# A graph network's first layer with 40 of its turns moved from TensorE to DMA, more idle products ahead of it, and its last stores on two queues

**Profile.** How to read it: one execution, slowest core, us unless ns; L and a number is a source line. 1 busy time by engine, 2 the same in 40 slices (tenths; PEclk the granted TensorE clock), 3 DMA queues, 4 the chain that set the end, 5 groups by cost and what they waited for, 6 DMA issues and landing times.

```text
span 503.6 us, 19945 instructions
## 1 busy us (share of the span) xinstructions
PE 485.2 (96%) x8042; PEld 457.8 (91%) x8042; DVE 422.7 (84%) x1081; ACT 248.5 (49%) x701; POOL 142.1 (28%) x380
## 2 busy tenths in 40 slices
PE   4789999999999999999999999999999999999996
PEld 4668887888888898999999999999999999999995
DVE  6979999999999959877777777777888888888884
ACT  1379999999999975433333333332211111111111
POOL 3522423333426400433333333332111111111110
PEclk8999999999999999999999999999999999999999
DMA  2329213020202000000000000000000200020010
GB/s 69 93 56 150 71 24 80 23 76 20 71 11 59 3 2 8 3 3 3 3 3 2 4 3 3 2 3 3 4 1 3 46 1 3 3 45 1 3 29 20
DMA packets 26488, 12.69 MB, mean 25 GB/s; under 512 B 22720, under 2 KB 25072, under 8 KB 26397
## 3 DMA queue, kind: packets, MB, share of 16 engines
q1 hardware_dynamic: 25423, 9.35, 8.9%
q0 software_dynamic: 672, 2.01, 1.5%
q10 hardware_dynamic: 302, 0.06, 0.1%
HBM read 6.28 MB, written 4.19 MB: 21 GB/s over the span
## 4 chain that ended last, share of the span: by engine, by line
PE 91%; DVE 2%; DMA 2%; ACT 2%; issue 1%; SPq 0%; POOL 0%; DVEq 0%; ACTq 0%; POOLq 0%
PE diff L1090 34%; PE slab L1004 21%; PE iota_bank L1090 17%; PE diff L986 10%; PE diff L1055 2%; ACT hots L1141 1%; PE turn_t L1033 1%; DMA los<-in_dst_dram 1%; PE diff L1051 1%; PE slab L1033 1%; PE diff L1064 1%; PE slab L1090 1%; PE diff L1087 1%; DMA late<-in_dst_dram,begin_i 1%; PE iota_bank L1064 1%
## 5 line engine op out<-in xcount | busy, mean ns | idle before, releaser
L725 DVE TENSOR_TENSOR los<-mixed,iota_bank 128x5120 bf16<-128x5120 bf16 x49 | 137.8, 2817 | 7.5 <-PE slab L1004 6.3
L1004 PEld LDWEIGHTS slab<-hots,los 128*128 128x128 bf16 x2352 | 120.8, 98 | 13.3 <-issue 0.3
L1004 PE MATMUL slab<-hots,los 128*128 128x98 fp8e5 x2352 | 126.6, 209 | 0.0
L1141 ACT ACTIVATE hots<-diff 128x784 f16<-128x784 f32 x147 | 118.6, 852 | 5.5 <-PE diff L986 5.4
L1090 PE MATMUL diff<-late,mixed 128*128 128x128 f16 x1567 | 101.3, 219 | 0.0
L1090 PEld LDWEIGHTS diff<-late,mixed 128*128 128x128 fp8e4 x1567 | 95.8, 98 | 0.5
L1090 PE MATMUL diff<-los,mixed 128*128 128x129 f16 x1470 | 95.7, 220 | 0.0
L600 POOL TENSOR_TENSOR work<-work,h 128x64 f32<-128x64 f32 x97 | 31.1, 321 | 223.9 <-DVE work L859 223.9
L1090 PEld LDWEIGHTS diff<-los,mixed 128*128 128x128 fp8e4 x1470 | 89.3, 98 | 0.3
L986 PE MATMUL diff<-select,mixed 80*128 80x392 f16 x294 | 66.6, 330 | 5.0 <-ACT hots L1141 3.9
L1149 ACT ACTIVATE words<-slab 128x441 uint16<-128x441 f32 x98 | 60.1, 614 | 6.9 <-PE slab L1004 5.5
(11 more groups left out here) (194 smaller groups left out, 539.4 us busy)
## 6 DMA issues: line engine op xcount, KB each, us to landing
x_sb<-in_x_dram SPq DMA_DIRECT2D x4, 384.0 KB
rows_table<-rows SPq DMA_DIRECT2D x6, 252.0 KB, 2.6
mixed<-rows_table SPq DMA_DIRECT2D x18, 84.0 KB, 2.9
out_dram<-x_sb SPq DMA_DIRECT2D x8, 128.0 KB
los<-in_dst_dram SPq DMA_DIRECT2D x1, 750.0 KB
p_table<-p_rows_sb SPq DMA_DIRECT2D x24, 28.0 KB
p_table<-p_rows_sb SPq DMA_DIRECT2D x24, 7.0 KB
out_dram<-x_sb SPq DMA_DIRECT2D x4, 80.0 KB
```

The costliest lines, as they stand in the source:

```text
L725: nc.vector.tensor_tensor(out=los[:, b % LOS_RING].rearrange("e s (v t) -> e s v t", t=2), in0=key, in1=val, op=ALU.is_equal).then_inc(los ...
L1004: ins = nc.tensor.matmul(to, los[:, u // 2 % LOS_RING, u % 2 * ULOWS + low], pairs, start=(step == 0), stop=(step == USTEPS - 1), skip_gro ...
L1141: nc.scalar.activation(bass.AP(to.tensor, to.offset, [to.ap[0], [step, 2], [STEPS * BLOCKS, 8], [1, BLOCKS]]), diff[m % 2][:, :, 0:HALF].r ...
```

**Old kernel.**

| what | value |
| --- | --- |
| time of the kernel, median of 3 | 503.44 us (503.1 to 504.78) |
| time of the profiled execution | 505.44 us |
| span of the profiled execution | 503.6 us, mean granted TensorE clock 0.991 |
| TensorE busy (matmul) | 485.2 us, 96% of the span |
| VectorE, ScalarE, GpSimd busy | 422.7, 248.5, 142.1 us |
| 270 to 370 us, in the layers: TensorE, VectorE, ScalarE, GpSimd | 100.0, 77.6, 32.3, 32.1 us of 100 |
| one fp32 turn (L1033), its matmul record | 0.28 us, x97 |
| one position of the first layer: last product 300.50, sums 301.14 to 301.37, pair 301.48 to 301.85 (L866), turn of the pair 302.08, ScalarE's half 302.39, VectorE's half 302.70, weights' products 303.19, their result taken at 303.50 | |
| a DMA transpose's issue on SyncE's queue (L439) | 1.16 us, x6 |
| idle products L955 in the prefix | 3.37 to 6.11, 11.77 to 14.17, 15.43 to 19.84 us |
| what TensorE does after each group of them | next products start at 8.22, 15.28, 20.86 us |
| the end | last row of the output taken at 500.02 us, flag at 500.63 us |

**Computes.**

```python
# x (6250, 64) f32; src, dst (200000,) int32, sorted by dst; four weights (64, 64)
def conv(x, W1, W2):
    deg_out = clip(segment_sum(ones, src), 1)
    deg_in = clip(segment_sum(ones, dst), 1)
    norm = rsqrt(deg_out[src] * deg_in[dst])
    msg = (x[src] @ W1 + x[src] * x[dst] @ W2) * norm[:, None]
    return x @ W1 + segment_sum(msg, dst)
h = maximum(layernorm(x), 0)
h = relu(conv(h, W1_1, W2_1))
h = conv(h, W1_2, W2_2)
return x + h
```

**Patch.** For positions n = 6 to 45 of the first layer TensorE's turn is dropped. ScalarE copies the fp32 pair to fp16 (`save_high`), VectorE subtracts that copy from the pair for the low half (`low_turned`), both into a buffer `split` of 128x256 fp16, and SyncE's queue issues one transposing DMA of it from SBUF to SBUF into `halves_t`. Each such DMA waits for the one before it. The weights' products of position n move from product 43 of position n+1 to product 45 of position n+2, and what follows on them (`finish`, `save_layer`, `low_part`) moves one position later too. The two `split` and `halves_t` buffers are used in turn, as before.

In the prefix the three groups of idle products go from 24, 28 and 76 to 35, 36 and 92. The stores of blocks 42 to 47 go out by two queues (SyncE's and ScalarE's, two each) in place of four on SyncE's.

```diff
     halves_t = [work[:, (10 + 2 * i) * D:(12 + 2 * i) * D].bitcast(FP16).rearrange("p (k f) -> p k f", k=2) for i in range(2)]
+    split = [mixed[:, 2 * Q * 64 + 1024 + 256 * i:2 * Q * 64 + 1280 + 256 * i].bitcast(FP16) for i in range(2)]
     hist_of = hist[:].bitcast(U16).rearrange("p (q i) -> p q i", i=2)
...
     t_saved = sem("t_saved")
+    high_saved = sem("high_saved")
+    low_saved = sem("low_saved")
+    sums_turned = sem("sums_turned")
     rdi_ready = sem("rdi_ready")
...
               BLOCKS + 1: {}, BLOCKS + 2: {18: BLOCKS}, BLOCKS + 3: {6: BLOCKS + 1, 45: BLOCKS + 2}}
+    FIRST_BY_DMA, LAST_BY_DMA = 6, BLOCKS - 4
+    def by_dma(n):
+        return FIRST_BY_DMA <= n <= LAST_BY_DMA
+    def dma_turned(n):
+        return max(0, min(n, LAST_BY_DMA) - FIRST_BY_DMA + 1)
+    def pe_turned(n):
+        return n + 1 - dma_turned(n)
+    def finished_beside(n):
+        if n <= FIRST_BY_DMA or n > LAST_BY_DMA + 2:
+            return (n - 1,)
+        if n == FIRST_BY_DMA + 1:
+            return ()
+        return (n - 2,) if n < LAST_BY_DMA + 2 else (n - 2, n - 1)
...
                     sp.dma_start(wt_twice[half * D:(half + 1) * D, k], weights[2 + k]).then_inc(w_in, 16)
+            for n in range(FIRST_BY_DMA, LAST_BY_DMA + 1):
+                sp.wait_ge(low_saved, dma_turned(n))
+                sp.wait_ge(z_ready, n - 1)
+                if dma_turned(n) > 1:
+                    sp.wait_ge(sums_turned, 16 * (dma_turned(n) - 1))
+                sp.dma_start_transpose(halves_t[n % 2], split[n % 2]).then_inc(sums_turned, 16)
             for b0, b1 in STORES:
                 sp.wait_ge(y_ready, b1)
-                for s in range(4 if b1 < BLOCKS else 2):
+                for s in range(4 if b1 < BLOCKS - 1 else 2):
                     part, n = node_rows(out, s, b0, b1)
...
                 pool.wait_ge(s_ready, n + 1)
-                if n >= 2:
-                    pool.wait_ge(t_ready, n - 1)
+                if by_dma(n - 2):
+                    pool.wait_ge(low_saved, dma_turned(n - 2))
+                elif n >= 2:
+                    pool.wait_ge(t_ready, pe_turned(n - 2))
                 if n < BLOCKS:
...
                 if 4 <= n < BLOCKS:
-                    low_part(n - 1)
+                    for m in finished_beside(n):
+                        low_part(m)
...
                 if n >= 2:
-                    dve.wait_ge(t_ready, n - 1)
+                    if not by_dma(n - 2):
+                        dve.wait_ge(t_ready, pe_turned(n - 2))
                     dve.wait_ge(product_ready, n - 1)
...
                 a = n % 2
-                dve.wait_ge(t_hi_saved, n + 1)
+                if by_dma(n):
+                    dve.wait_ge(high_saved, dma_turned(n))
+                    nc.vector.tensor_tensor(out=split[a][:, 128:256], in0=pair[a].rearrange("p k f -> p (k f)"),
+                                            in1=split[a][:, 0:128], op=ALU.subtract).then_inc(low_saved, 1)
+                    return
+                dve.wait_ge(t_hi_saved, pe_turned(n))
                 nc.vector.tensor_tensor(out=halves_t[a][:, 1], in0=t_ps[a][:, 0:128], in1=halves_t[a][:, 0],
...
             for n in range(TOGETHER + 1, POSITIONS + 1):
-                finish(n - 1)
+                for m in finished_beside(n):
+                    finish(m)
                 if n == BLOCKS:
...
             pe.wait_ge(consts, 10)
-            keep_running(24)
+            keep_running(35)
             pe.wait_ge(samples_ready, 1)
...
-            keep_running(28)
+            keep_running(36)
             turn()
-            keep_running(76)
+            keep_running(92)
             pe.wait_ge(select_ready, 1)
...
                 if n >= 2:
-                    pe.wait_ge(t_hi_saved, min(n - 1, BLOCKS))
-                    pe.wait_ge(t_lo_saved, min(n - 1, BLOCKS))
+                    pe.wait_ge(t_hi_saved, pe_turned(min(n - 2, BLOCKS - 1)))
+                    pe.wait_ge(t_lo_saved, pe_turned(min(n - 2, BLOCKS - 1)))
                 if n - 2 >= BLOCKS:
...
                 a = n % 2
-                if n < BLOCKS:
-                    pe.wait_ge(t_lo_saved, n + 1)
+                if by_dma(n):
+                    pe.wait_ge(sums_turned, 16 * dma_turned(n))
+                elif n < BLOCKS:
+                    pe.wait_ge(t_lo_saved, pe_turned(n))
                 else:
...
                 turns, weighs = TURNS.get(n, {EARLY: n - 1}), WEIGHS.get(n, {LATE: n - 1})
+                if n not in TURNS:
+                    if by_dma(n - 1):
+                        turns, weighs = {}, {}
+                    if by_dma(n - 2):
+                        weighs = {LATE - 3: n - 2, **weighs} if weighs else {LATE + 2: n - 2}
                 parts, width = (parts0, 2 * D + 1) if layer == 0 else (parts1, 2 * D)
...
             def save_t(n):
-                act.wait_ge(t_ready, n + 1)
+                act.wait_ge(t_ready, pe_turned(n))
                 if n >= 2:
                     act.wait_ge(z_ready, n - 1)
                 if n < BLOCKS:
                     nc.scalar.activation(halves_t[n % 2][:, 0], t_ps[n % 2][:, 0:128], ACT.Copy).then_inc(t_hi_saved, 1)
                 else:
                     nc.scalar.activation(pair_t[n % 2], t_ps[n % 2][:, 0:128], ACT.Copy).then_inc(t_saved, 1)
+            def save_high(n):
+                act.wait_ge(pair_ready, n + 1)
+                act.wait_ge(product_ready, n + 1)
+                if by_dma(n - 2):
+                    act.wait_ge(sums_turned, 16 * dma_turned(n - 2))
+                nc.scalar.activation(split[n % 2][:, 0:128], pair[n % 2].rearrange("p k f -> p (k f)"),
+                                     ACT.Copy).then_inc(high_saved, 1)
...
                     nc.scalar.activation(h_t, h_turn_ps, ACT.Copy).then_inc(h_t_saved, 1)
-                save_t(n - 1)
+                if not by_dma(n - 1):
+                    save_t(n - 1)
                 if n == BLOCKS:
                     save_layer(n - 1)
                 if n < POSITIONS - 1:
                     save_sums(n)
                 if n < BLOCKS:
-                    save_layer(n - 1)
-            act.wait_ge(y_ready, BLOCKS)
-            for s in range(2, 4):
-                part, n = node_rows(out, s, BLOCKS - 1, BLOCKS)
-                act.dma_start(part, x_sb[32 * s:32 * s + n, BLOCKS - 1:BLOCKS]).then_inc(y_out, 16)
+                    for m in finished_beside(n):
+                        save_layer(m)
+                if by_dma(n):
+                    save_high(n)
+            for b0, b1 in STORES[-2:]:
+                act.wait_ge(y_ready, b1)
+                for s in range(2, 4):
+                    part, n = node_rows(out, s, b0, b1)
+                    act.dma_start(part, x_sb[32 * s:32 * s + n, b0:b1]).then_inc(y_out, 16)
 def general_start(nc, c, x, src, dst, weights, out):
```

**Estimate beforehand.** It took TensorE's unbroken stream of products to bound the first layer. From 503.4 us it took 4.6 for the turns and 0.7 for the prefix, giving 498.1, and predicted 498.2 us, range 495.8 to 501.5.

**After the run.** The edit hardly moved the run time (-0.34%).

The kernel with the change took 501.85 us (median of 13 executions, 500.66 to 505.82), the kernel before 504.01 us (13 executions, 503.05 to 505.99). The ratio is 0.9966, with a 95% interval of 0.9952 to 0.998: 1.7 us faster, 1.0 to 2.4. The forecast was 498.2 us and 5.2 us faster. The profiled execution took 501.85 us and its span is 500.1 us.

The account below looks back on a forecast made before the run.

Parts of the forecast that it names:

- 40 turns off TensorE: First layer, positions 6 to 45: dropping 40 fp32 turns of 0.12 us saves 4.8 us, about 4.6 after the stretch's ends.
- waits for the transposes: First layer: TensorE should not wait for the transposing DMAs, as about 0.6 us is to spare; no cost counted.
- idle products in the prefix: Prefix: added idle products hold the clock as the first two units run, saving up to 1.6 us; 0.7 counted.
- stores on two queues: End of the kernel: stores split over two queues end behind the same last row, so 0 us.
- TensorE is the limit in the first layer: First layer: TensorE never pauses; a position costs 3.09 us, of which the fp32 turn takes 0.12 us.
- the two ends of the stretch: First layer, positions 6 to 45: a deduction for both ends, bringing the 4.8 us saving to about 4.6.
- the room that was read for them: ScalarE and VectorE can take the added copy and subtraction, being busy only 32 and 78 of 100 us.
- the overlap of the transposes with TensorE: First layer: halves ready at about 2.4 us, transpose landed at about 5.0, reader at 5.6; about 0.6 us spare.
- The forecast's rival: First layer: transposes take say 3.5 us, each awaiting the last; positions cost 3.6 us, kernel about 522; slower had chance 0.08.
- its own two stretches: Prefix, while the first two units ran: granted clock 0.53 for 2.2 us and 0.68 for 2.1 us.

**Why the forecast was wrong.**

The main cause: TensorE waits for late transposes. The change took 40 turns of 0.12 us off TensorE's stream, 4.8 us where 4.6 was forecast, and gave 3.1 us of it back in six waits for a DMA that landed up to 4.2 us after its issue in place of 2.3. With the same DMAs and copies, but the weights' products of the turned positions (all but the last two) reading another block, so that none of them waited, the kernel took 499.91 us against 503.8, 4.2 us faster, where the whole change is 1.7 us faster. With the reader of the turned block, the weights' products, moved 0.99 us earlier the waits grew to 12.0 us and the kernel to 511.59 us against 503.8; with 0.45 us more room between issue and reader (3.87 us for 3.42) they shrank to 1.1 us, and it took 500.85 us against 503.7.

| term | forecast | measured |
| --- | --- | --- |
| 40 turns off TensorE | 4.6 us less | 4.8 us less |
| waits for the transposes | none | 3.1 us more |
| idle products in the prefix | 0.7 us less | nothing that shows in the median; with the stores 0.35 us less (1.2 less to 0.4 more) |
| stores on two queues | 0 | about 0.3 us less |
| sum | 5.3 us less | 2.0 us less; timed: 1.7 (1.0 to 2.4) |

- That TensorE is the limit in the first layer, and that each turn costs it 0.12 us with no wait, was right: a position's time fell from 3.09 to 2.97 us and nothing else set it. The 0.2 us that the forecast took off for the two ends of the stretch was not lost. ScalarE and VectorE had the room that was read for them (33 and 80 of 100 us with the change).
- The step that failed is the overlap of the transposes with TensorE: they land 2.6 us after their issue, 0.6 us is to spare, so TensorE should not wait. The median was even better, 2.3 us, and the room from the issue to the reader was 3.42 us, not 3.2 (a turn that landed at 3.57 us made TensorE wait 0.15). The step took a median for all of them; six landed after their reader's place and cost 3.1 us. A stream in program order that waits for each of 40 transfers pays for every one later than its room. The trace of the kernel before had the warning: its own six transposes had this spread (min/median/max), and the slowest, issued at 153.05 us, is the only one of the six with a 16 KB packet of instruction loading beside it (the packets of queue 8 from its issue to its landing; the other five took 2.40 to 2.69 us):

```profile
DMA to landing us min/median/max: 2.4/2.6/4.2
q8 instruction: 1, 0.02, 1.8%
```

- The forecast's rival had the right place, a transpose longer than its room, but took it as a steady 3.5 us for all and put the kernel at about 522 us (its own figures, 40 positions of 3.6 in place of 3.09 us, add 20.4 us and give 523 to 524). The landings have two kinds: most take 2.3 us, and 11 of 40 took 3.1 to 4.2 us. Six of these were later than 3.42 us, by 3.0 us in all, which is the wait. The other part of that rival, that each transpose waits for the one before, cost nothing here: the next one was issued up to half a microsecond late, but took 2.3 us.
- What makes them late: in five kernels with these DMAs, 200 transposes, 56 landed later than 2.9 us, and every one of the 56 had a 16 KB packet of instruction loading in flight between 1.17 us after its issue began, where an ordinary issue ends, and its landing. No transpose without one there took over 2.7 us. In six of the 56 the packet ended while the issue still ran, and it was the issue that was long, 1.86 to 2.45 us; in the other 50 the transpose's packets were held up. Where the packet began 1.4 to 1.9 us after the issue, as the transpose's own small packets were running, the landing came at 3.6 to 4.4 us (20 transposes). Eight of the 64 that had such a packet landed by 2.9 us all the same; in four of these it began only 2.2 us or more after the issue. This is a coincidence counted in the traces; the loading itself was not changed in any run, so it is well supported but not shown by an experiment. That the late landings cost the time is shown by three: the reader that waits for nothing, the earlier reader, and the wider room.
- The Trainium skill, DMA: Bandwidth & Descriptors, section Queues, rings and completion order, says that each DMA engine takes turns between its queues a whole packet at a time. By that rule, a transpose's share on the engine that holds a 16 KB packet waits for its end, and the trace agrees: in the transpose of 4.14 us the last 18 of the 288 packets stand at the end of the 16 KB packet, 2.88 us after the issue, or later. That wait is only a part of the delay of up to 1.9 us: in the 50 transposes whose packets were held up the landing came 0.74 to 1.21 us after the last packet's end, where an ordinary one comes 0.3 us after it. Why this last step is longer the runs leave open.
- The prefix: the forecast took 0.7 us from a profile in which the granted clock was 0.53 and 0.68 as the first two units ran. That the added idle products hold the clock is borne out as far as eight profiles go: it was 1.00 there in all five with them, and dipped in two of three with the old counts, which cost 1.2 to 1.5 us by the third unit (the forecast's "up to 1.6"; its own two stretches give 0.47 x 2.2 + 0.32 x 2.1 = 1.7). What failed is that one profile was taken as typical. A second profile of the kernel before had 1.00 there, and read its first sum at 197.74 us, against 199.42 in the first and 197.94 with the change; of 35 timed executions of the kernel before only nine had a mean clock of 0.995 or less, and they were the nine slowest. And where the added idle products do give a lead, TensorE waited 0.7 to 1.3 us at 161 us for the DMA of the last tile's rows in three of the five kernels with them. With the added products and the new stores alone the kernel took 503.7 us against 503.8.
- The stores: from the reading of the last sums to the end of the span it took 8.3, 8.5 and 8.3 us in three profiles with the old stores, and 8.0, 8.0, 8.1, 8.0 and 8.0 us in five with the new ones. The forecast had 0, as it looked at the last row alone, and the span ends with the stores.

**What to carry to other kernels.**

When work moves from a full engine to a DMA that the engine then waits for in program order, budget with the longest landing that the trace shows and not with the median; place the reader so late, or give the buffers one more turn, that the late ones fit too. Look for instruction loading in the list of DMA queues: this unrolled stream loaded 16 KB every 6.6 to 8.8 us, on average every 2.5 positions, and short transfers with a tight reader met it. And before a gain is read from a dip of the clock in one profile, see whether a second execution has the dip, and how many of the timed executions have the lower mean clock.

**What the runs showed of the hardware.**

- A transposing DMA of 128x256 fp16 elements from SBUF to SBUF takes 1.17 us of its queue to issue and lands 2.28 us after the issue's start when alone. Of the 200 landings of the five kernels 125 lie within 0.1 us of that.
- One 16 KB packet of instruction loading took 0.88 to 1.67 us in the five kernels, and a transpose beside it landed up to 2.1 us later than one alone (4.38 us in place of 2.28). The changed kernel's profile has 64 packets on that queue, for 16,074 matmuls and weight loads. The Trainium skill, Runtime: NRT & Kernel Launch, section Instruction fetch mechanics, gives blocks of 16 KiB or 256 instructions, loaded while the engine runs on; by an estimate from that, 16,074 instructions would make 63 blocks, and the trace agrees with its 64. TensorE never waited for its own instructions in the first layer; it waited for data that came late behind them.
- A full fp32 turn of 128x128 costs TensorE 0.12 us within a stream of products, though its record is 0.28 us long. Taking 40 of them away moved the layer by 4.8 us.
- The same program ran its prefix with a granted clock of 0.53 for 2.2 us in one execution and with no dip there in another, for 1.7 us of difference at the first sum. With 16 more idle products right ahead of the first unit, and 19 more before those, none of five profiles had the dip.
